# A front rebuilt in a Mamba, attention and FFN kernel: early tokens, taps made on VectorE, shifted copies from SBUF, new stream orders

## What was changed

- The tokens of chunk 0 are loaded first; constants behind them. The bias split, the rows from it and the diagonals move into the F streams (`sync_setup`, `vector_split`, `vector_diag`, `scalar_setup`). Scratch is cleared as f32 words.
- Chunk 0's 16 x weight tiles are cast at once, without slots, into the buffers of `wp` and `XR` (`xw`); they are kept in HBM after all casts. The z weights still go through `fw`, their outputs into the PSUM banks of P, their bias columns into one shared bank. P's first weights and residual loads wait until the x weights are used and kept.
- The block-diagonal taps are made by VectorE from a 128x256 table and the 128x32 group mask, in four products into `dA` (`vector_taps`), and stored to HBM in four transfers.
- `d_xin` is gone in all chunks: the shifted copies are read from `xh` in SBUF, which holds 16 columns of history in front. The tails of a chunk are copied to `hist` and back by DMA.
- Chunk 0's activations stay in `hT` (`xcv`, `zcv`): no `d_xs` store, no read back, no loads for its scans. The small projection is accumulated tile by tile between convolutions; the z projections follow.
- `plan_order` has new constants for every stream, chunk and engine, and a model of two DMA rings; a scan's replicas are two steps for SyncE instead of one.

```diff
 def plan_order(steps, start):
-    SHIFT = {"F": -1.0, "S": 0.0, "P": 1.0}
-    BIAS = {"SP": {"F": -14.773, "S": -12.619, "P": -16.743},
...
-    WINDOW = {"SP": 0.05, "POOL": 0.133, "DVE": 2.126, "ACT": 1.89, "PE": 0.05}
+    LEAD = {
+        "SP": {
+            "F": (-29.353, -35.332, -30.83, -29.007, -21.721, -35.003),
...
+    WINDOW = {"SP": 0.025, "POOL": 0.006, "DVE": 1.965, "ACT": 1.486, "PE": 0.0}
+    RELOAD = 30.15
...
-                lst.append(k + SHIFT[s] + BIAS[e][s] + cum.get(k, 0.0) / max(tot[k], 1e-9))
+                lst.append(k + LEAD[e][s][k] + cum.get(k, 0.0) / max(tot[k], 1e-9))
...
+    cwv = DX[:, 0, 0:256]
+    CW0 = dA[:, :, :].rearrange("p a b -> p (a b)")[:, 0:4096].bitcast(BF16).rearrange("p (c t) -> p c t", c=16)
+    def xw(c):
+        if c < 10:
+            return wp[:, c // 2, (c % 2) * 1024:(c % 2) * 1024 + 1024]
+        return XR[:, (c - 10) // 2, (c % 2) * 512:(c % 2) * 512 + 512].bitcast(BF16)
+    def xcv(g):
+        T = chunks[g // 16]
+        return hT[:, 2 * g * T:(2 * g + 1) * T] if g < 16 else XS[:, g % 3, 0:T]
...
     def sync_prelude(sy):
-        for dst, src in ((eye[:, :], h_eye), (Gm[:, :], h_G), (sel[:, :], h_sel), (Aq[:, :], h_A),
+        for j in range(2):
+            sy.dma_start(out=fxr[:, j, :], in_=hx[j * 128:(j + 1) * 128, :]).then_inc(*at("fx%d" % j, 0, j, by=16))
+        for dst, src in ((eye[:, :], h_eye), (gam[:, :], h_gam), (Gm[:, :], h_G), (cwv, h_cw), (bev[:, :], h_bin),
...
+            def tails_in(c):
+                sl = c % 2
+                sy.wait_ge(*sv("x4%d" % sl, *((k, c - 2) if c >= 2 else (k - 1, c + 14))))
+                sy.wait_ge(*sv("th%d" % sl, k - 1, c))
+                sy.dma_start(out=xh[:, sl, 0:16], in_=hist[:, c, :]).then_inc(*at("tf%d" % sl, k, c, by=16))
             def x4_load(c):
                 sl = c % 2
+                if k:
+                    tails_in(c)
+                    yield k, 0.4
+                else:
+                    sy.wait_ge(*sv("azero", 2))
                 sy.wait_ge(*sv("xe", k, c))
-                sy.dma_start(out=d_xin[c, :, 16 + t0:16 + t0 + T], in_=xh[:, sl, 0:T]).then_inc(*at("xst%d" % sl, k, c, by=16))
-                yield k, 0.06
+                if k:
+                    sy.wait_ge(*sv("tf%d" % sl, k, c))
                 if c >= 2:
                     sy.wait_ge(*sv("fm", k, "c", c - 2))
                 elif k >= 1:
                     sy.wait_ge(*sv("fm", k - 1, "c", c + 14))
-                sy.wait_ge(*sv("xst%d" % sl, k, c))
                 for s in range(4):
+                    src = xh[32 * s:32 * s + 32, sl, :]
                     sy.dma_start(out=x4[:, sl, s, 0:T + 12],
-                                 in_=bass.AP(d_xin.tensor, (c * 128 + 32 * s) * XP + 1 + t0, [[XP, 32], [1, 4], [1, T + 12]])
+                                 in_=bass.AP(src.tensor, src.offset + 1, [list(src.ap[0]), [1, 4], [1, T + 12]])
                                  ).then_inc(*at("x4%d" % sl, k, c, by=16))
+                if k < NCH - 1:
+                    sy.dma_start(out=hist[:, c, :], in_=xh[:, sl, T:T + 16]).then_inc(*at("th%d" % sl, k, c, by=16))
...
     def gpsimd_F(gp):
+        for c in range(16):
+            gp.dma_start(out=xw(c), in_=h_win[c, :, :]).then_inc(*at(xcast(c)[0], c, by=16))
+            yield 0, 0.6
...
+        for c in range(NFW):
+            cast_z(c)
+            yield 0, 0.6
+        for c in range(16):
+            keep_x(c)
+            yield 0, 0.6
+        for c in range(16):
+            keep_z(c)
+            yield 0, 0.6
+            if c + NFW < 16:
+                cast_z(c + NFW)
                 yield 0, 0.6
...
+    def vector_taps(ve, i):
+        ve.wait_ge(*sv("const"))
+        ve.tensor_mul(out=CW0[:, 4 * i:4 * i + 4, :].rearrange("p c (a t) -> p (c a) t", a=16),
+                      in0=cwv[:, 64 * i:64 * i + 64].rearrange("p (a o) -> p a o", o=1).to_broadcast((128, 64, 32)),
+                      in1=Gm[:, :].rearrange("p (o t) -> p o t", o=1).to_broadcast((128, 64, 32))).then_inc(*at("cwb", i))
...
+            def small(c):
+                te.wait_ge(*sv("sc", 0, c))
+                if c == 0:
+                    te.wait_ge(*sv("wsm"))
+                m = te.matmul(out=SB0[0:96, 0:T], lhsT=WxT[:, c * 96:(c + 1) * 96], rhs=xcv(c), start=(c == 0), stop=(c == 15))
```

More of the change, by code:

```diff
@@ new lines, in landing @@
+def landing(gives, end, pipes, ring):
+    for n in {g[0].rstrip("0123456789") for g in gives}:
+        work, packet = PIPE.get(n, (0.2, 20))
+        begin = max(pipes[ring], end)
+        other = pipes[1 - ring]
+        slow = 1.0 + (90.0 if ring else 200.0) / packet
+        if begin < other:
+            shared = min(work, (other - begin) / slow)
+            pipes[1 - ring] += shared
+            pipes[ring] = begin + shared * slow + (work - shared)
+        else:
+            pipes[ring] = begin + work
+    return pipes[ring] + 2.0
@@ new lines, in plan_order @@
+def plan_order(steps, start):
+    LEAD = {
+        "SP": {
+            "F": (-29.353, -35.332, -30.83, -29.007, -21.721, -35.003),
+            "S": (-31.891, -35.799, -31.458, -39.715, -26.224, -32.625),
+            "P": (-24.488, -29.566, -21.887, -31.298, -23.988, -28.873),
+        },
+        "POOL": {
+            "F": (-28.857, -28.257, -26.351, -25.202, -27.055, -20.417),
+            "P": (-2.39, 5.98, 1.209, 7.117, 3.421, 8.442),
+        },
+        "DVE": {
+            "F": (25.83, 26.164, 28.837, 21.531, 23.988, 29.876),
+            "S": (38.561, 39.348, 37.159, 31.168, 45.479, 45.536),
+            "P": (2.917, 4.91, 7.334, 6.215, 12.955, 6.908),
+        },
+        "ACT": {
+            "F": (-8.934, -10.212, -0.438, -4.272, 2.218, -4.617),
+            "S": (1.759, 3.02, 3.894, 6.596, 4.443, 7.743),
+            "P": (-53.384, -54.431, -59.527, -59.677, -49.311, -49.949),
+        },
+        "PE": {
+            "F": (22.989, 20.637, 37.908, 25.261, 25.6, 23.613),
+            "S": (-37.747, -45.473, -43.827, -34.231, -31.277, -38.745),
+            "P": (-13.871, -17.459, -11.927, -12.869, -17.523, -13.403),
+        },
+    }
+    MARGIN = {
+        "SP": {"F": 0.0, "S": 3.129, "P": 0.155},
+        "POOL": {"F": 0.337, "P": 0.0},
+        "DVE": {"F": 0.0, "S": 0.0, "P": 0.0},
+        "ACT": {"F": 0.0, "S": 0.0, "P": 0.0},
+        "PE": {"F": 0.0, "S": 1.162, "P": 0.0},
+    }
+    WINDOW = {"SP": 0.025, "POOL": 0.006, "DVE": 1.965, "ACT": 1.486, "PE": 0.0}
+    RELOAD = 30.15
@@ L150, in plan_order @@
         if moved:
-            land, pipe = landing(moved, end, pipe)
+            land = landing(moved, end, pipes, e == "POOL")
         for g in st["gives"]:
@@ L345, in sync_prelude @@
[L345 to L352, removed]
@@ new lines, in sync_setup @@
+    def sync_setup(sy, part):
+        if part == 0:
+            sy.wait_ge(*sv("lo"))
+            sy.dma_start(out=d_hl[0:1, :].rearrange("o (p c) -> (o p) c", p=128), in_=bhi).then_inc(*at("hld", by=16))
+            sy.dma_start(out=d_hl[1:2, :].rearrange("o (p c) -> (o p) c", p=128), in_=blo).then_inc(*at("hld", by=16))
+        elif part == 1:
+            sy.wait_ge(*sv("hld"))
+            sy.wait_ge(*sv("uz"))
+            for dst, a, n in ((WdtT[64:66, :], 0, 2048), (E1[4:6, :], 2048, 4096), (E4[4:6, :], 6144, 1024),
+                              (E4[6:8, :], 7168, 1024), (E4[12:14, :], 8192, 1024)):
+                sy.dma_start(out=dst, in_=d_hl[:, a:a + n]).then_inc(*at("hrow", by=16))
+        elif part < 4:
+            h = part - 2
+            sy.wait_ge(*sv("dgb"))
+            sy.dma_start(out=bass.AP(d_dg.tensor, h * 8 * 128 * 256, [[256, 128], [128 * 256, 8], [1, 256]]),
+                         in_=Ustage()[:, 8 * h:8 * h + 8, :]).then_inc(*at("dgs", by=16))
+        else:
+            i = part - 4
+            sy.wait_ge(*sv("cwb", i))
+            sy.dma_start(out=bass.AP(d_cw.tensor, i * 4 * 128 * 512, [[512, 128], [128 * 512, 4], [1, 512]]),
+                         in_=CW0[:, 4 * i:4 * i + 4, :]).then_inc(*at("cws", by=16))
@@ L410, in sync_F @@
                     yield from x4_load(c + 1)
[L411 to L415, removed]
+                if k == 0 and c in (0, 5, 6, 8, 10, 12, 14):
+                    sync_setup(sy, {0: 1, 5: 2, 6: 3}.get(c) or c // 2)
+                    yield 0, 1.0
+                if k:
+                    yield from xs_store(c)
+            for h in range(2) if k else ():
+                if h == 0:
+                    sy.wait_ge(*sv("fm", k, "z", 15))
                     sy.wait_ge(*sv("xss0", k, 14))
@@ L419, in sync_F @@
                     sy.wait_ge(*sv("xpa", k))
-                sy.dma_start(out=fxn[:, :, 0:T] if k else hv(T)[:, 8 * h:8 * h + 8, :],
+                sy.dma_start(out=fxn[:, :, 0:T],
                              in_=bass.AP(d_xs.tensor, h * 8 * 128 * 2 * LT + 2 * t0, [[2 * LT, 128], [128 * 2 * LT, 8], [1, T]])
                              ).then_inc(*at("xrl%d" % h, k, by=16))
```

(99 more changed lines are left out.)

278 lines of the change are left out of this document (134 added, 144 removed), and 6 rows, old and new, of the table SEMS.

## The program it belongs to

```python
x = x + mamba(layernorm(x))       # in-projection, 15-tap causal convolution, selective scan, out-projection
x = x + ffn(layernorm(x))         # 1024 -> 4096 -> 1024, gelu, low-rank terms from 16 of the tokens
x = x + block_attention(layernorm(x))   # 16 heads, blocks of 64 tokens
x = x + ffn(layernorm(x))

# mamba, ED = 2048, N = 16, K = 15
xz = xn @ W_in.T + b_in;  xin, z = xz[..., :ED], xz[..., ED:]
xc = silu(causal_depthwise_conv(xin, conv_w) + conv_b)
dt_low, Bm, Cm = split(xc @ W_x.T)
delta = softplus(dt_low @ W_dt.T + b_dt)
h = h * exp(delta * A) + delta * B * xc;   y = sum(h * C) + xc * D
out = x + (y * silu(z)) @ W_out.T + b_out
```

## Where the time went without the edit

| | before |
|---|---|
| time, median of 3 (us) | 3132.14 (3130.6 to 3142.39) |
| profiled execution: slowest core's span (us) | 3122.2 |
| spans of the 8 cores (us) | 3085.3 to 3122.2 |
| VectorE busy | 2151.4 us, 69% |
| TensorE busy (matmul) | 2056.7 us, 66% |
| ScalarE busy | 1738.2 us, 56% |
| HBM read, written | 462.13 MB, 80.97 MB |
| chain that ended last | TensorE 41%, DMA 22%, ScalarE 15%, issue 8%, SyncE's queue 7%, VectorE 6% |

### Profiler output for the unedited kernel

The page is one execution under the profiler, slowest core; times in us unless marked ns, Lnnn a source line. Parts: engine busy times, 40 slices in busy tenths (PEclk is TensorE's granted clock), DMA queues, the critical chain, the costliest instruction groups (busy, mean ns, idle before and its releaser), DMA issues.

```text
span 3122.2 us, 53791 instructions; the slowest of 8 cores (3085.3 to 3122.2 us)
## 1 busy us (share of the span) xinstructions
PE 2056.7 (66%) x18464; PEld 1410.4 (45%) x18464; DVE 2151.4 (69%) x1818; ACT 1738.2 (56%) x2950; POOL 481.6 (15%) x904
## 2 busy tenths in 40 slices
PE   1333554465543678976878977868868678667868
PEld 0222222243332554643554644645644556435757
DVE  2007898668678588898788888888889788870020
ACT  1116775566444557676648577558668466550222
POOL 2221110111210111111111111111111111101211
PEclk9996776777876888997889989979979889878979
DMA  7756675979993687765688766777766756535545
GB/s 133 151 135 179 186 201 144 223 190 237 244 251 120 198 292 211 240 200 170 171 262 222 223 195 198 216 216 214 221 183 205 228 163 189 154 98 193 193 159 196
DMA packets 339085, 609.06 MB, mean 195 GB/s; under 512 B 42730, under 2 KB 209066, under 8 KB 338818
## 3 DMA queue, kind: packets, MB, share of 16 engines
q0 software_dynamic: 107312, 365.62, 40.1%
q1 hardware_dynamic: 231508, 240.01, 28.7%
HBM read 462.13 MB, written 80.97 MB: 174 GB/s over the span
## 4 chain that ended last, share of the span: by engine, by line
PE 41%; DMA 22%; ACT 15%; issue 8%; SPq 7%; DVE 6%; ACTq 0%; DVEq 0%; POOLq 0%
PE PB L1410 17%; PE PB L1457 10%; ACT dA L1141 7%; DMA d_xin<-xh 6%; PE FB L1301 5%; DMA x<-d_xin 4%; SPq L386 3%; DMA XS<-d_xs 3%; PE PB L1494 2%; DVE U L808 2%; DMA hT<-d_yg 2%; ACT L1141 2%; PE FB L1320 1%; SPq L462 1%; DMA d_xs<-xs 1%
## 5 line engine op out<-in xcount | busy, mean ns | idle before, releaser
L808 DVE TENSOR_TENSOR_SCAN U<-dA,U 128x3088 bf16<-128x3088 f32 (+1 forms) x192 | 1128.0, 5875 | 100.2 <-ACT dA L1141 99.8
L1141 ACT ACTIVATE dA<-DXR,Aq 128x384 f32<-128x384 f32 (+1 forms) x1536 | 742.2, 567 | 160.9 <-DVE U L808 81.8
L1410 PE MATMUL PB<-wp_sb,hT 128*128 128x256 bf16 x5120 | 609.1, 278 | 105.3 <-DMA hT<-d_yg 68.0
L1410 PEld LDWEIGHTS PB<-wp_sb,hT 128*128 128x128 bf16 x5120 | 509.9, 100 | 185.0 <-issue 115.1
L1457 PE MATMUL PB<-xnP,wp_sb 128*128 128x384 bf16 (+1 forms) x3072 | 543.0, 325 | 61.2 <-ACT hT L1229 60.9
L1301 PE MATMUL FB<-fxn,fw 128*128 128x384 bf16 (+1 forms) x1536 | 336.4, 379 | 154.6 <-ACT xs L1096 100.3
L655 POOL DMA_DIRECT2D wp_sb<-d_wp x392 | 207.2, 529 | 1406.8 <-PE PB L1457 744.5
L1457 PEld LDWEIGHTS PB<-xnP,wp_sb 128*128 128x128 bf16 x3072 | 313.2, 103 | 239.1 <-issue 102.7
L792 DVE TENSOR_TENSOR U<-DXR,bcB_sb 128x3072 bf16<-128x3072 bf16 (+1 forms) x192 | 302.1, 1576 | 160.0 <-DMA DXR<-DX 146.7
L1301 PEld LDWEIGHTS FB<-fxn,fw 128*128 128x128 bf16 x1536 | 167.6, 116 | 299.3 <-issue 243.9
L824 DVE TENSOR_TENSOR U<-U,bcC_sb 128x3072 bf16<-128x3072 bf16 (+1 forms) x192 | 302.3, 1574 | 0.3
(11 more groups left out here) (123 smaller groups left out, 2205.5 us busy)
## 6 DMA issues: line engine op xcount, KB each, us to landing
wp_sb<-d_wp POOLq DMA_DIRECT2D x392, 512.0 KB, 5.0
DXR<-DX SPq DMA_DIRECT2D x256, 288.0 KB, 6.2
fw<-d_win POOLq DMA_DIRECT2D x160, 256.0 KB, 4.5
wp_sb<-d_qv POOLq DMA_DIRECT2D x60, 512.0 KB, 5.4
x<-d_xin SPq DMA_DIRECT2D x256, 99.0 KB, 3.7
DXR<-DX SPq DMA_DIRECT2D x128, 192.0 KB, 4.3
wp_sb<-wp POOLq DMA_DIRECT2D x40, 512.0 KB, 14.2
d_wp<-wp_sb POOLq DMA_DIRECT2D x40, 512.0 KB, 13.2
```

The source lines that it names most:

```text
L808: ve.tensor_tensor_scan(out=u, data0=dA[:, p % 2, 0:8 * (T + 2)], data1=u, initial=0.0, op0=ALU.mult, op1=ALU.add).then_inc(*at("scan", p))
L1141: a = ac.activation(out=seg(dA, p % 2, T)[:, 4 * h + j, 2:T + 2], in_=DXR[:, p % 3, h, 0:T], func=AF.Exp, scale=Aq[:, col:col + 1])
L1410: m = te.matmul(out=PB[:, b, q2 * 256:(q2 + 1) * 256], lhsT=lhs(pc * 8 + kk, j), rhs=w[:, kk * 256:(kk + 1) * 256], start=(pc == 0 and kk ...
```

## Timing with the edit

Run time went down by 2.6%.

| | before | after |
|---|---|---|
| time, median of 4 (us) | 3131.37 (3122.35 to 3142.39) | 3056.54 (3045.74 to 3190.41) |
| ratio, after to before | | 0.974 (0.9703 to 0.9776) |
| profiled execution, slowest core's span (us) | 3122.2 | 3044.3 |
| HBM read, written | 462.13 MB, 80.97 MB | 420.18 MB, 70.42 MB |

A forecast was written before the change was run, and what follows sets the result against it. The prediction took latency, not an engine, to bound the kernel where the change acts. It summed 3132 - 120 (front) + 30 (given back) - 25 (later chunks) to about 3017 us, and predicted 3015 us, range 2955 to 3075.

The forecast's parts named there:

- What bounds the front: Chunk 0 before the first scan: latency, not an engine, bounds it; sixteen tiles pass HBM serially, about 8.8 us each.
- Where the first scan was: VectorE's first scan in the kernel before, placed at 262.42 us and expected at about 142 us after the change.
- The head, 35 us forecast: Kernel start: with tokens landing first, the first x projection starts at about 28 us instead of 63.58, 35 us earlier.
- The tiles, 65 us forecast: Chunk 0's 16 tiles: without the store, about 4.7 us each, 75 us instead of 141, 65 us less.
- Read back and stores, 20 us forecast: Before the first scan: the 4.16 us read back and some stores that evictions wait for go, 20 us.
- The 30 us to be given back: From 750 to 1000 us, chunk 0's dense weights are cast and kept under a denser stream of scans: 30 us lost.
- 25 us to be won: Chunks 1 to 5: no store ahead of the shifted loads, together with the new orders, 25 us gained.
- the stretch that was pointed at: 750 to 1000 us, DMA engines busy 0.82 of the time, where 30 us of the head start would be lost.
- 5 us lost were counted: Behind the first scan: 30 us given back set against 25 us won in chunks 1 to 5.
- 120 forecast: Front up to VectorE's first scan: the scan comes 120 us earlier, at about 142 us.
- 3015 us: Whole kernel: predicted time, range 2955 to 3075 us; chance 0.93 of being faster by over 0.5%.
- Slower after all: Saturated stretch: VectorE waits for chunk 1's late projections and replicas, losing 140 us more, for 3160 us; slower had chance 0.04.

## Looking back

### Why the kernel is 2.6% faster and not 3.7%

The main cause is the front. The first scan of VectorE comes 67 us earlier (169.8 us instead of 236.7, medians of the cores), and this head start reaches the end: the way from the first scan to the end is 2857 us after and 2876 us before. Of the 86 us by which the median core ends earlier, 67 lie ahead of the first scan. That a head start is carried was tested on both kernels. Where the tokens of the changed kernel were loaded late, so that the first scan came 14 or 27 us later, the time rose by 18 or 21 us, each with an interval that leaves little or no rise possible. The firmer case is the kernel before: with shifted copies read from SBUF in chunks 1 to 5 it took 0.9888 of its time, and with chunk 0's as well 0.9826, the first scan 26 us earlier; on their common chip the second took 28 us less in the mean, and the two sets of times do not overlap.

The head start is not enough by itself. With the store to HBM added again in chunks 1 to 5, in the order planned for the kernel without it, the first scan still came at 170.5 and 172.6 us, and yet the kernel took 1.0085 and 1.0012 of the time of before: nothing of the gain was left. No order was planned for the changed kernel with its store, so how much of the gain needs the direct copies, and how much only an order that fits, stays open.

Point by point:

- **What bounds the front.** It was said to be a chain of latencies: constants and zeros ahead of the tokens, then a store to HBM and a load back for each tile. That holds: the engines' work hardly changed (VectorE 2151.4 us busy before and 2153.0 after, TensorE 2056.7 and 2064.4, ScalarE 1738.2 and 1722.9), and the first scan still moved by 67 us.
- **Where the first scan was.** It was read at 262.42 us, from the chain of waits. That was a later scan, the first that happened to lie on the chain; VectorE's timeline has the first at 240.31 us, and 170.71 us after. The mark was 22 us too late, and the stretch between the last tile and the first scan, from which 20 us were to go, was 35.9 us long and not 58.
- **The head, 35 us forecast.** 25.6 us came (first projection 63.58 to 37.97 us). Tokens first did not make the projection first: it waits for the constants as well. The tokens had landed by 7 us; the thirteen constants, behind them on the same queue and beside 16 weight casts on the other, were complete only at 31.04 us.
- **The tiles, 65 us forecast.** From the first projection to the last tile's eviction it took 104.7 us instead of 140.9: 36 us. This is the term that was missized most. Each tile was to cost 4.7 us and cost about 6.5. The chain shows about 2.2 us for the copies of most tiles, but 11.67 us at the start (the second tile's), under the stores that keep the weights in HBM, and 17.68 us for the last, under the casts of the dense part, which start once chunk 0's x weights are done with. Less 2.2 us each, these two come to 25 of the 29 us missed (an estimate); the other tiles cost close to what was forecast.
- **Read back and stores, 20 us forecast.** From the last tile's eviction to the first scan it took 28.0 us instead of 35.9: 8 us. With the dense part's casts held until the last convolution, the last tile's copies took 2.20 us and the first scan did not move (171.5 us). The replicas that the first scan needs were then held up instead: a median of 27.4 us to land, against 8.7 us. The burst of casts is a cost of its own, which only changes its victim.
- **The 30 us to be given back, and 25 us to be won, behind the front.** Chunk 0's scans took 324 us instead of 300, so 24 us did go back, but there, ahead of chunk 1's first scan, and not in the stretch that was pointed at: chunk 1 took 532 us against 531. Chunks 2 and 3 then took 60 us less, chunk 4 took 15 us more. The sum over the cores' medians is 19 us won, where 5 us lost were counted. The two misses, 53 us too much in front (120 forecast, 67 by the medians) and 24 us too little behind, hide one another in part. That 3015 us lay within 1.4% of the measured 3056.54 owes as much to this luck as to the mechanism. The parts behind the front are read from one execution of each kernel.
- **Slower after all, by an order that lets chunk 1's projections fall behind.** It did not happen, but it lay near. With the store to HBM added in chunks 1 to 5 of the changed kernel, on top of the transfers of the tails, the kernel took 1.0085 of the time of before, 108 us more than the changed one, and 85 us more where SyncE ran a step of another stream between the store and its wait. In the kernel before, the store exchanged for the tails gave 35 us. A part of the difference may be that store and tails were paid together in the first two. The orders differ too: before, chunk 1's tiles took 156 us with the store and 158 without; in the new order 168 with it and 140 without. SyncE has one queue and a fixed order of steps, and in it the replicas of the scans stand behind the tiles' transfers. By the Trainium skill, DMA: Bandwidth & Descriptors, "Anatomy of one DMA — SWDGE (gpsimd) path", a semaphore wait happens on the issuing sequencer before dispatch, while the DMA engines only work off their queues; the trace agrees for SyncE's queue, with 297.1 us that it stood at the store's landing. That the fixed order couples the two streams is argued from this and from the 34 us by which chunk 1's first scan came late; a run with the store on another queue, which would part latency from coupling, was not made.
- **The orders.** With the constants of before in the planner the changed program took 0.9811 of the time of before, the first scan at the same 169.8 us. So about 22 us of the gain are the new constants', all behind the first scan.

What stays open: how the 19 us behind the front divide between direct copies and orders. The parts measured alone (35 us for the later chunks' copies, 22 us for the constants) sum to more than the 19 us; that each has its worth only beside the other would explain it, and is not shown. The changed kernel was also not timed beside its variants.

### To carry to other kernels

Measure a forecast from the event itself, on the engine's timeline, and not from its first appearance on the chain of waits. When loads are brought forward, everything that the first consumer waits for has to be ahead of the bulk traffic, not only the large operand. Where many streams share a queue in a fixed order, what a transfer costs depends on that order: judge a removal and the order that was made for it together. A head start reached the end here although VectorE, which carries the stretch behind it, was busy only 71% of the span; whether it does elsewhere is best tested by delaying the start.

### What the runs showed of the hardware

- Bulk transfers of GpSimd's queue held up small ones of SyncE's. The four copies of a tile, 67 KB each, which land 2.2 us after the last issue where little else moves, took 11.67 us while the 256 KB stores of the weights were landing, and 17.68 us under five casts of 512 KB and two loads of 512 KB. A wait that one semaphore counts for thirteen transfers says nothing of the last of them alone. The Trainium skill says in DMA: Bandwidth & Descriptors, "Queues, rings and completion order", that a DMA engine goes round its queues and drains a packet of one before it turns to the next; the rows agree with sharing, and show how long a small transfer can wait.
- Copies from SBUF to SBUF landed sooner than loads of the same shape from HBM. The first 250 us of the kernel before, with direct copies in all chunks and then only in the later ones (KB each, median us from issue to landing):

```profile
x<-xh SPq DMA_DIRECT2D x64, 67.0 KB, 3.3
```

```profile
x<-d_xin SPq DMA_DIRECT2D x64, 67.0 KB, 4.9
```

  The copies were faster although the DMA engines were no less busy (0.68 to 0.86 of the time from 75 to 175 us, against 0.69 to 0.76). In the changed kernel, whose DMA engines were 0.46 to 0.49 busy from 75 to 125 us, the median was 2.4 us.
- The clearing of `U` took half the time as f32 words. Before, then after:

```profile
L668 DVE MEMSET U<- x1: 7778/7778/7778, 17.9 to 17.9; 128x9264 bf16 x1
```

```profile
L725 DVE MEMSET U<- x1: 3918/3918/3918, 3.1 to 3.1; 128x4632 f32 x1
```

  The Trainium skill, VectorE: DVE Perf Modes, "Zero memsets can be issued as uint32 (trn2)", states that a memset takes a cycle for each element whatever its type; the trace agrees, with 7.78 and 3.92 us for the same bytes. The gain is not in the time of the kernel: after, the clearing ends at 7 us, long before the constants are complete.
- TensorE ran most of chunk 0's tiles at the lower of its two levels, before and after, though one row says otherwise. The same 25 us in the kernel before on core 5, before on core 1, and after on core 2 (the last three columns are PEclk, the granted clock; DMA share; GB/s):

```profile
75.00:100.00 25.00, 9.00 (x96) 5.96 (x95) 0.47 (x3) 3.50 (x8) 7.98 (x15) 1.00 0.71 146
```

```profile
75.00:100.00 25.00, 8.55 (x94) 5.60 (x93) 0.47 (x3) 3.72 (x8) 7.55 (x15) 0.50 0.73 148
```

```profile
75.00:100.00 25.00, 15.88 (x168) 10.99 (x169) 4.32 (x7) 5.26 (x12) 0.00 (x0) 0.61 0.49 123
```

  Cores 5 and 1 are of one execution and do the same work, and the row of core 5 gives 1.00 (2.4 GHz) where that of core 1 gives 0.50 (1.2 GHz). The matmuls decide it. Eight projection matmuls on core 5 before, and then two such groups after, the first at a granted clock of 0.50, the second at 1.00, once TensorE was at work again behind an idle stretch of 19.69 us:

```profile
73.74 1.89 PE L1301 MATMUL FB<-fxn,fw 128*128 128x256 bf16 x8
```

```profile
143.52 1.90 PE L1418 MATMUL PB<-fxn,fw 128*128 128x256 bf16 x8
...
145.47 1.03 PE L1418 MATMUL PB<-fxn,fw 128*128 128x256 bf16 x8
```

  With 1.89 us core 5 was at the pace of the lower level. So a granted clock of 1.00 ahead of any change in it has to be held against the time of a matmul. What the higher level would have saved in the front no run shows.
